# A two-layer gated cross-attention and expert network on one core: context attention, routing and scattering in one block, and the two ends of main attention cut

## What was changed

- Context attention and `route` of the first experts become one block, `attend_and_route`, written out for the four batches. In batch b, the routing of batch b - 1 stands between the steps of attention; the routing of the last batch and the tables of blocks follow. ScalarE, not GpSimd, makes the bfloat16 copies of the rows.
- GpSimd issues the scatter of batch b - 1 within that block, for batches 0 to 2. The scatter of batch 3 stays in the block with the clearing and the keys and values.
- The place in the sorted rows is made in the fused block from rank alone; the place of the result, which needs each expert's first block, moves into the block of keys and values (`ResultPlaces`): half of the tiles after batch 2 and half after batch 3 on VectorE.
- In main attention TensorE no longer waits for the head pattern (`head_placed`) ahead of the first unit but sixteen units before the end of the run-up; the first scores are issued between those units. The head pattern's transfers stand ahead of the second group's load. The last batch is written out of the loop, without the loads, units and scores past the last group.

```diff
-def context_attention(nc, k):
...
+def attend_and_route(nc, k, mix, router_in, routed):
...
+        BANKS = 2
+        bank_a = [ps(f"bank_a{n}", [P, S]) for n in range(BANKS)]
+        bank_b = [ps(f"bank_b{n}", [P, S]) for n in range(TB)]
+        bank_l = ps("bank_l", [P, 512])
+        bank_r = ps("bank_r", [P, 512])
...
+        @block.gpsimd
+        def _(pool):
+            nc.gpsimd.memset(before[:, 0:E], 0.0).then_inc(cleared, 1)
+            nc.gpsimd.memset(zeros[:, :], 0.0).then_inc(zeros_set, 1)
+            for n in range(WIDE_RING):
+                k.wide.load(k, pool, n, n)
+            for b in range(NB):
+                pool.wait_ge(place_ready, b + 1)
+                pool.wait_ge(row_kept, (b + 1) * TB)
+                if b + 1 < NB:
+                    scatter_batch(nc, k, mix, b, k.sent)
...
+            def route_rows(b):
+                def turn_row(j):
+                    pe.wait_ge(row_ready, (b - 1) * TB + j + 1)
+                    turned(rows_use(b, j), [row[j][:, c * P:(c + 1) * P] for c in range(HC)])
+                turn_row(0)
+                for j in range(TB):
+                    if j + 1 < TB:
+                        turn_row(j + 1)
+                    score(b, j)
...
+                pe.wait_ge(bank_a_kept, first + CC + 2)
+                for j in range(TB):
+                    need(pe, mix_added, (b - 1) * TB + j + 1)
+                    nc.tensor.matmul(bank_b[j][:, :], qT[:, j * P:(j + 1) * P], kT[:, :],
+                                     start=True, stop=True).then_inc(energy_made, 1)
+                if b >= 1:
+                    route_rows(b)
+                pe.wait_ge(normed_ready, (b + 1) * TB)
+                for c in range(HC):
+                    turned(normed_use(b, c), [normed[:, j * H + c * P:j * H + (c + 1) * P] for j in range(TB)])
+                pe.wait_ge(probs_ready, (b + 1) * TB)
+                for c in range(TB):
+                    turned(probs_use(b, c), [probs[:, j * S + c * P:j * S + (c + 1) * P] for j in range(TB)])
+                for j in range(TB):
+                    for c in range(HC):
+                        if j == 0:
+                            pe.wait_ge(bank_a_kept, probs_use(b, c) + 1)
+                        mm = nc.tensor.matmul(bank_b[j][:, :], normedT[:, c * S + j * P:c * S + (j + 1) * P],
+                                              probsT[:, c * S:(c + 1) * S], start=(c == 0), stop=(c == HC - 1))
+                    mm.then_inc(mix_made, 1)
+                if b >= 1:
+                    make_ranks(b)
+            route_rows(NB)
+            make_ranks(NB)
...
+            def keep_row(b, j):
+                act.wait_ge(energy_made, min(b + 1, NB) * TB)
+                need(act, logits_made, (b - 1) * TB + j - 1)
+                keep(rows_use(b, j), rowT[j % 2][:, :])
+                t = (b - 1) * TB + j
+                act.wait_ge(row_ready, t + 1)
+                nc.scalar.activation(k.rows[:, t * H:(t + 1) * H], row[j][:, :], ACT.Copy).then_inc(row_kept, 1)
+            def root(b):
+                nc.scalar.preload_act_table_set(ROOT_SET)
+                act.wait_ge(var_ready, b)
+                nc.scalar.activation(deviation[:, :], veps[:, :], ACT.Sqrt).then_inc(sqrt_ready, 1)
+                nc.scalar.preload_act_table_set(POWER_SET)
...
+            def make_places(b):
+                dve.wait_ge(rank_made, b)
+                dve.wait_ge(bank_a_made, normed_use(min(b, NB - 1), HC))
+                for pair in range(2):
+                    tiles = [(n, 2 * pair + n, (b - 1) * TB + 2 * pair + n) for n in range(2)]
+                    for n, j, t in tiles:
+                        need(dve, picked_out, t - 1)
+                        nc.vector.tensor_tensor(choice_view(picked[n]), choice_view(hot[:, t * K * E:(t + 1) * K * E]),
+                                                bank_r[:, j * E:(j + 1) * E].unsqueeze(1).to_broadcast([P, K, E]),
+                                                ALU.mult).then_inc(picked_in, 1)
+                    for n, j, t in tiles:
+                        dve.wait_ge(picked_in, t + 1)
+                        nc.vector.tensor_reduce(rank[:, t * K:(t + 1) * K], choice_view(picked[n]), AX_X, ALU.add).then_inc(picked_out, 1)
+                dve.wait_ge(picked_out, b * TB)
+                at = slice((b - 1) * TB * K, b * TB * K)
+                nc.vector.scalar_tensor_tensor(mix.place[:, at], expert_at[:, at], float(mix.region), rank[:, at],
+                                               ALU.mult, ALU.add).then_inc(place_ready, 1)
...
+            for b in range(NB):
+                if b >= 1:
+                    scales(b)
+                    norm_rows(b)
...
+                if b >= 1:
+                    choose(b, 0)
+                    choose(b, 1)
...
+                dve.wait_ge(moments_ready, (b + 1) * TB)
+                nc.vector.tensor_scalar(veps[:, :], moments[:, 1::2], EPS, None, ALU.add).then_inc(var_ready, 1)
+                if b >= 1:
+                    make_places(b)
+            scales(NB)
+            norm_rows(NB)
+            choose(NB, 0)
+            choose(NB, 1)
+            make_places(NB)
...
+def scatter_last_batch(nc, k, mix, block):
+    @block.gpsimd
+    def _(pool):
+        scatter_batch(nc, k, mix, NB - 1, k.sent)
+        pool.wait_ge(k.sent, NT * mix.chosen * 16)
...
+    def pick(self, nc, dve, first, tiles):
+        for pair in range(first, first + tiles, 2):
+            for n in range(2):
+                t = pair + n
+                need(dve, self.picked_out, t - 1)
+                nc.vector.tensor_tensor(choice_view(picked[n]), choice_view(self.routed.hot[:, t * K * E:(t + 1) * K * E]),
+                                        self.routed.first_block[:, :].unsqueeze(1).to_broadcast([P, K, E]),
+                                        ALU.mult).then_inc(self.picked_in, 1)
+            for n in range(2):
+                t = pair + n
+                dve.wait_ge(self.picked_in, t + 1)
+                nc.vector.tensor_reduce(self.first[:, t * K:(t + 1) * K], choice_view(picked[n]), AX_X,
+                                        ALU.add).then_inc(self.picked_out, 1)
...
-        with dve.Fori(0, NB) as b:
+        for b in range(NB):
             keys.rotate(nc, k, dve, b)
             keys.split(nc, dve, b)
+            if b == 2:
+                places.pick(nc, dve, 0, 2 * TB)
+            elif b == 3:
+                places.pick(nc, dve, 2 * TB, 2 * TB)
+        places.place(nc, dve)
...
+        def beyond(group, ahead):
+            return isinstance(group, int) and group + ahead >= NB * GROUPS
...
             load(0, 0)
-            load(0, 1)
             sp.wait_ge(head_wide, 1)
             for g in range(GROUPS):
                 sp.dma_start(ks[PART_ROWS:PART_ROWS + TOP_ROWS, g * SLOT:(g + 1) * SLOT], of_head_wide[:, :]).then_inc(head_placed, 16)
+            load(0, 1)
             place(0, 0)
-            with sp.Fori(0, NB) as b:
-                for g in range(GROUPS):
-                    group = b * GROUPS + g
-                    sp.wait_ge(scores_made, (group + 1) * 2 * HG)
-                    load((b + (g + 2) // GROUPS) % NB, (g + 2) % GROUPS)
-                    place(group + 1, (g + 1) % GROUPS)
+            with sp.Fori(0, NB - 1) as b:
+                four_groups(b)
+            four_groups(NB - 1)
...
-            pe.wait_ge(head_placed, GROUPS * 16)
             pe.wait_ge(loaded[0], LOAD)
             for u in range(HG * TB):
                 unit(0, 0, u)
             turn_tops(0)
             pe.wait_ge(loaded[1], LOAD)
             for u in range(AFTER):
+                if u == AFTER - QUAD * 4:
+                    pe.wait_ge(head_placed, GROUPS * 16)
+                    pe.wait_ge(tops_placed, 16)
                 unit(1, 1, u)
-            pe.wait_ge(tops_placed, 16)
-            for h in range(QUAD):
-                for n in range(2):
-                    scores(h, 0, h, n)
-            with pe.Fori(0, NB) as b:
+                if u >= AFTER - QUAD * 4 and u % 2 == 1:
+                    scored = (u - AFTER + QUAD * 4) // 2
+                    scores(scored // 2, 0, scored // 2, scored % 2)
+            def four_groups(b):
...
                         def one_unit(u):
+                            if beyond(group, 1 if h < TURN_STEP else 2):
+                                return
                             if h < TURN_STEP:
                                 unit(group + 1, (g + 1) % GROUPS, AFTER + h * UNITS + u)
                             else:
                                 unit(group + 2, (g + 2) % GROUPS, (h - TURN_STEP) * UNITS + u)
...
+            with pe.Fori(0, NB - 1) as b:
+                four_groups(b)
+            four_groups(NB - 1)
...
-            with nc.sbuf_tensor("ctx_rows", [P, NT * C], F32) as k.ctx_rows:
-                set_up(nc, k)
-                context_attention(nc, k)
```

(133 more changed lines are left out.)

328 lines of the change are left out of this document (added).

## The computation

```python
def _L0_xattn_ref(teacher_logits, teacher_features, Wq, bq, Wk, bk):       # context attention
    query = jnp.einsum('bnc,dc->bnd', teacher_features, Wq) + bq           # (4, 512, 128)
    key = jnp.einsum('bnc,dc->bnd', teacher_features, Wk) + bk
    attention = jax.nn.softmax(jnp.einsum('bnd,bmd->bnm', query, key), axis=-1)
    return jnp.einsum('bln,bmn->blm', teacher_logits, attention)

def _L0_ffn_ref(hidden_states, gate_w, gate_proj, up_proj, down_proj):     # 64 experts, 8 of them per token
    x2d = hidden_states.reshape(-1, H)
    routing_weights = jax.nn.softmax(x2d @ gate_w, axis=-1)
    routing_weights, selected_experts = jax.lax.top_k(routing_weights, 8)
    routing_weights = routing_weights / jnp.sum(routing_weights, axis=-1, keepdims=True)
    sorted_sel = jnp.argsort(selected_experts.reshape(-1))
    sorted_inputs = jnp.take(x2d, sorted_sel // 8, axis=0).astype(jnp.bfloat16)
    ...

def _L1_xattn_ref(x, ctx, pos_map, ctx_pos_map, Wq, Wkv, Wout, bout):      # main attention: 32 heads of 16
    q = (x @ Wq).reshape(b, n, N_HEADS, HEAD_DIM)
    k, v = jnp.split(ctx @ Wkv, 2, axis=-1)
    ...
    w = jax.nn.softmax(jnp.einsum('bqhd,bkhd->bhqk', q, k) * scale, axis=-1)
    attn = jnp.einsum('bhqk,bkhd->bqhd', w, v)
    return attn.reshape(b, n, N_HEADS * HEAD_DIM) @ Wout + bout

x = x + jnp.tanh(g_xattn[0]) * _L0_xattn_ref(_layernorm(x), ctx_1024, ...)
x = x + jnp.tanh(g_ffn[0]) * _L0_ffn_ref(_layernorm(x), ...)
x = x + jnp.tanh(g_xattn[1]) * _L1_xattn_ref(_layernorm(x), ctx_1024, pos, pos, ...)
x = x + jnp.tanh(g_ffn[1]) * _L1_ffn_ref(_layernorm(x), ...)               # 8 experts, 2 per token
```

## Baseline

| | |
|---|---|
| median of 3 runs | 2417.78 us (2415.88 to 2426.59) |
| profiled execution | 2421.51 us, span 2420.0 us |
| mean granted TensorE clock | 0.852 |
| TensorE busy | 1736.0 us (72%) |
| VectorE busy | 1395.3 us (58%) |
| ScalarE busy | 800.4 us (33%) |
| GpSimd busy | 551.2 us (23%) |

### Its profile

The page is one execution under the profiler, slowest core; times in us unless marked ns, Lnnn a source line. Parts: engine busy times, 40 slices in busy tenths (PEclk is TensorE's granted clock), DMA queues, the critical chain, the costliest instruction groups (busy, mean ns, idle before and its releaser), DMA issues. The chain is left out here.

```text
span 2420.0 us, 38178 instructions
## 1 busy us (share of the span) xinstructions
PE 1736.0 (72%) x7810; PEld 889.4 (37%) x7811; DVE 1395.3 (58%) x3171; ACT 800.4 (33%) x1676; POOL 551.2 (23%) x752
## 2 busy tenths in 40 slices
PE   2877038588888736772898989995970599999980
PEld 1436013355555424440232323231360244444440
DVE  4447425477777748873788888774651233333335
ACT  2221012477777723330355555553020011111110
POOL 0003377333330077700011111110015100000005
PEclk9995568899999957885799999997955799999995
DMA  3003367699996497956565656661104712341106
GB/s 109 0 10 73 111 231 255 171 250 253 248 247 171 130 348 284 368 195 109 75 82 84 94 83 87 81 81 56 52 5 173 300 53 108 117 173 45 46 30 205
DMA packets 229247, 338.42 MB, mean 140 GB/s; under 512 B 32924, under 2 KB 169692, under 8 KB 222940
## 3 DMA queue, kind: packets, MB, share of 16 engines
q1 hardware_dynamic: 144124, 183.52, 30.3%
q0 software_dynamic: 52224, 123.77, 19.3%
q10 hardware_dynamic: 32832, 30.42, 3.8%
HBM read 245.01 MB, written 126.22 MB: 153 GB/s over the span
## 5 line engine op out<-in xcount | busy, mean ns | idle before, releaser
L1766 DVE TENSOR_REDUCE xa_top<-xa_bank_u 128x1 f32<-128x512 f32 x568 | 367.0, 687 | 123.6 <-PE xa_bank_u L1626 114.7
L1742 ACT ACTIVATE xa_p<-xa_bank_s 128x1024 f32<-128x1024 f32 x264 | 258.1, 1023 | 293.4 <-PE xa_bank_s L1646 293.4
L1626 PE MATMUL xa_bank_u<-xa_ks,xa_qs 96*128 96x512 bf16 x568 | 228.1, 420 | 78.4 <-DMA xa_ks<-xa_of_head_wide 43.0
L2015 PE MATMUL ex_bank_h<-ex_w,ex_xT 128*128 x640 | 284.1, 597 | 0.0
L873 PE MATMUL ex_bank_gu<-wide_gate_up,ex_xT 128*128 x768 | 158.7, 330 | 46.9 <-issue 35.4
L707 POOL DMA_INDIRECT mix_sorted<-rows,kept_mix_place x160 | 157.1, 982 | 130.1 <-issue 51.1
L1615 POOL DMA_DIRECT2D attendedT<-xa_attended x128 | 62.3, 487 | 509.5 <-DVE xa_attended L1802 500.3
L2094 DVE TENSOR_TENSOR ex_glu<-ex_bank_h,ex_bias 128x512 f32<-128x512 f32 x40 | 27.7, 692 | 256.2 <-PE ex_bank_h L2015 256.2
L2015 PEld LDWEIGHTS ex_bank_h<-ex_w,ex_xT 128*128 128x128 f32 x640 | 119.6, 192 | 135.7 <-issue 135.7
L1646 PE MATMUL xa_bank_s<-xa_qs,xa_ks 120*128 120x512 bf16 x528 | 163.8, 398 | 2.1 <-ACT xa_p L1742 2.0
L1626 PEld LDWEIGHTS xa_bank_u<-xa_ks,xa_qs 96*128 96x128 bf16 x568 | 52.2, 99 | 277.5 <-DVE xa_top L1766 206.3
(11 more groups left out here) (265 smaller groups left out, 2859.2 us busy)
## 6 DMA issues: line engine op xcount, KB each, us to landing
ex_xs<-mix_sorted SPq DMA_DIRECT2D x192, 128.0 KB, 5.5
mix_results<-ex_ys ACTq DMA_DIRECT2D x192, 128.0 KB, 5.7
cq_raw<-in_L_ffn_w_dram SPq DMA_DIRECT2D x24, 1024.0 KB, 12.3
wT<-cq_turned_w SPq DMA_DIRECT2D x24, 1024.0 KB, 13.8
ex_w<-wT POOLq DMA_DIRECT2D x8, 2048.0 KB, 8.7
xa_qs<-query_parts SPq DMA_DIRECT2D x108, 128.0 KB, 5.1
xa_ks<-key_parts SPq DMA_DIRECT2D x108, 128.0 KB, 8.7
wide_gate_up<-in_L_ffn_gate_proj_dram POOLq DMA_DIRECT2D x64, 192.0 KB, 5.4
```

The lines of the kernel that those rows point to most:

```text
L1626: nc.tensor.matmul(bank_u[u % 2][:, :], qs[0:PART_ROWS, at + j * P:at + (j + 1) * P], ks[0:PART_ROWS, at:at + S], start=True, stop=True).t ...
L1742: nc.scalar.activation(p[half * QUAD + j][:, n * 2 * S:(n + 1) * 2 * S], bank_s[n][:, :], ACT.Exp).then_inc(exp_ready, 1)
L1766: nc.vector.tensor_reduce(top[:, j * HG + h:j * HG + h + 1], bank_u[u % 2][:, :], AX_X, ALU.max).then_inc(unit_used, 1)
L2015: mm = nc.tensor.matmul(bank_h[n % 2][:, half * I1:(half + 1) * I1], xT[n % 2][:, c * P:(c + 1) * P], w1[:, ds(slot * UP + (half * HC + c) ...
```

## Expected

Bounds taken: TensorE in context attention, VectorE and low-clocked TensorE in routing, then clearing, keys, values and picks, and TensorE in main attention. Sum: 2418 - 12 (fused block) - 0 (keys and values) - 43 (main attention) = 2363 us, range 2336 to 2388.

## Measured

New time over old: 0.9745, so faster.

The kernel after takes 2357.32 us (median of 4 runs, 2353.64 to 2359.88) against 2416.83 us of the kernel before on the same chip: ratio 0.9745, 95% interval [0.9715, 0.9775], faster.

What follows compares the result with a forecast made beforehand.

Steps and rivals of the forecast that it cites:

- Main attention, forecast 43 us: Main attention as a whole: 43 us saved, from an earlier start, scores inside the last sixteen units and surplus removed.
- The 17 us ahead of the first unit: Start of main attention: without the wait until the head pattern lands, the units start about 17 us earlier.
- Scores between the last units: Main attention's run-up: first scores issued inside the last sixteen units give some 3 us more.
- The surplus at the end: End of main attention: 56 units and 16 score matmuls go, about 30 us of TensorE; ScalarE's exponentials keep some, so 23.
- The fused block's compute: Context attention with routing: 33 us for batch 0, 46 for each of batches 1 to 3, a 50 us tail.
- 28 instead of 48 us for routing: Fused block: TensorE's 48 us of routing should take about 28 at the higher clock.
- it ends near 264: End of the fused block: near 264 us instead of 276, 12 us saved.
- The stretch of keys and values, forecast 0 saved: Clearing, keys and values after the fused block: ends where the hidden scatter used to end, about 0 saved.
- The moved picks: Stretch of keys and values: 16 products and 16 sums, 22 us, partly exposed there, about 15 us.

## Looking back

### Why the prediction came out, and which of its steps did not

The kernel was forecast at 2363 us (2336 to 2388) and took 2357.3, 60 us less than before. The cause is two separate gains: 46 us in main attention's ends, and 19.8 us by which the block with keys and values starts earlier (255.5 instead of 275.3 us). The pieces are taken from the two profiled executions, which differ by 64.5 us.

- **Main attention, forecast 43 us.** It takes 46.2 us less, and the changed attention alone in the old kernel took 46 us off that stretch (ratio 0.9797, interval 0.976 to 0.9833). The three terms were 17 us ahead of the first unit, 3 for scores between units, and 23 at the end; they measured 17.3, 8.9 and 21.7, and the loop between became 1.7 us longer. In five traces with the same loop that part takes 402.9 to 413.1 us (406.9 before), so the 1.7 us say nothing.
- **The 17 us ahead of the first unit** came as forecast, from the wait on the head pattern that no longer stands there (of the 43 us that TensorE had waited, 33.8 fall into main attention's block): in the trace of before the first group's values had landed at 1115.2 us, 17.3 us before the pattern let the first unit start. A second edit overlaps with it: the pattern is now issued ahead of the second group's load, 6.6 us after the block's start instead of 14.8. With the wait put back ahead of the first unit and the new order kept, the first unit came only 5.7 us later, so the order alone reaches 11.6 us of the 17.3. That the later wait needs no help from the order is read from the trace of before, and no run tried it.
- **Scores between the last units** were undersized, 3 instead of 8.9 us. The first exponential starts 32.7 us after the first unit instead of 42.4, while units still run: 43 of the run-up's 56 units have begun by then, where before all 56 had, and the last of them begins 41 us after the first in both. At the first division 8.9 us of this are left. So ScalarE's first exponentials, 1.02 us each, no longer follow the last unit. This too is read from the traces.
- **The surplus at the end** was sized about right, 21.7 us where 23 were forecast. The last two groups, where the surplus units and scores stood, take 39.6 us instead of 61.3, and 39.6 also in the old kernel with the changed attention alone. In the last 30 us of the block after the change TensorE is still busy 24 us, and VectorE is idle for 9.2, 7.8 and 4.3 us, waiting for TensorE's output bank: the chain of summing, inverting and spreading is then no longer filled by surplus units. No run tried this edit by itself.
- **The fused block's compute was forecast 36 us too long.** Estimated were 33 us for the first batch, 46 for each of the next three and 50 for the tail (routing of the last batch and the tables), an end near 264 us. VectorE's last table stands at 227.6. A batch takes 36 to 37 us (77.5, 113.4, 150.6 and 187.8 are the ends), 28 us less over the three, as TensorE's routing fills attention's idle time: it is busy 31 to 34 us of each batch, at a granted clock of 0.98 to 1.00. Over attention and routing together its busy time fell from 161.5 to 142.0 us for the same 589 matmuls, as most of routing's no longer run at 0.52 of the clock; the forecast had counted on this, 28 instead of 48 us for routing, and the 142.0 less the 113.8 us of attention before leave 28.2. The tail takes 40 us: before, 36.7 us passed from the last choice to the block's end, with the picks of sixteen tiles and the running sums one after another; now it is 13, since a quarter of the picks is left there.
- **What then ended the block was not forecast.** The step that failed is "it ends near 264", an end by compute alone. GpSimd can scatter from 118.9 us on, needs 1.27 us for each of 96 transfers and some longer ones, 126.7 us in all, and holds the block's end to 255.5, so 27 of the 46.8 us earned in compute go back. By the forecast's own times it would hardly have mattered: the third batch's places would have come near 214 us (43 + 33 + 3 x 46), and an estimate of 32 times 1.27 us from there ends near 255, ahead of 264. With only the scatters of two batches in the block, the next one started at 231.2 us and the kernel took 0.9615 of the old time instead of 0.9745; with none in it, at 229.7 us and 0.9632. So the part of the change that scatters three batches early costs more than it gives. The Trainium skill ("DMA: Bandwidth & Descriptors", section "SWDGE vs HWDGE vs iDMA") says that for a DMA issued from GpSimd a core of GpSimd itself computes the descriptors in software; the trace fits, since GpSimd is busy 0.96 us with each transfer and issues one at a time, but what it does in that time no run shows.
- **The stretch of keys and values, forecast 0 saved,** gave 3.0. The chain was as told: clearing, then the weight behind it in the sync queue, then keys and values, which begin at 316 us. What ends it changed, as forecast: before, GpSimd's scatter, 168.4 us after the block's start; now VectorE's last moved pick and the places behind it, also 168.4 us after it. The first expert matmul follows the places by 5.5 us where it followed the scatter by 8.6. The moved picks were estimated at 15 us exposed; in the trace the eight tiles' picks at the end lie open with 10 us and the eight after batch 2 with less than 1.
- **Clock.** Routing had run at a granted clock of 0.51 to 0.52, the lower level (1.2 GHz), between VectorE's steps; in the fused batches it is 0.98 to 1.00 (2.4 GHz), where TensorE is idle 3.5 to 8.3 us of a window of 36 to 39, and it falls back to 0.50 in the tail, where TensorE works 13 of 37 us. The Trainium skill ("TensorE: Matmul & The Clock Gate", section "What's actually happening") says that the throttled clock is the default state and that activity releases it; these windows agree.

What was argued from traces alone, and not tried by a run, is how the fused block's 46.8 us divide: about 24 us in the tail (36.7 to 13) and 23 in the overlap of routing with attention. The range held, but by luck in this part: two errors of over 25 us stood against each other in it, compute 36 us too slow, and a scatter that was not counted as a bound.

### What to carry to other kernels

When work moves to an engine that had been idle, count that engine's issue time from its first input on (here 96 times 1.27 us from 118.9 us) and see whether it ends before the block does; a block ends with its slowest engine, so move no more transfers than fit (here 64 did), and leave the rest in a stretch that is long for another reason. Where a wait is on a transfer, there are two ways out, to issue the transfer earlier and to wait for it later, and they need not add up: here the earlier issue alone reached 11.6 us and the later wait, by the trace of before, all of the same 17.3. Ask when the other data that is waited for lands, which bounds what either can give. Interleaving two stages paid here where each left the other's engine idle, and routing's matmuls ran at a granted clock of 0.98 to 1.00 instead of 0.52.

### What was not expected of the hardware

Between GpSimd's last scatter in the fused block (issued by 245.6 us, landed at 247.0) and the next block's first instruction on that engine 10.3 us pass, although nothing written in the block waits for the scatters to land; where the last issue had been 24 us earlier, the next block followed VectorE's last table after 1.2 us. What the 10 us consist of no run here shows; for 8.8 of them no scatter was under way. Some scatters took 2.0 us instead of 0.96 (as at 132.08 and 136.93 us in after). All 128 beside clearing, keys and values took 168 us in the kernel before and 173 in the changed kernel with none scattered early.
